# Build of the edge counts: the sources' low one-hots on GpSimd, the degrees' gathers spread over the steps

**Trace summary.** How to read it: one execution, slowest core, us unless ns; L and a number is a source line. 1 busy time by engine, 2 the same in 40 slices (tenths; PEclk the granted TensorE clock), 3 DMA queues, 4 the chain that set the end, 5 groups by cost and what they waited for, 6 DMA issues and landing times. The chain is left out here.

```text
span 4111.4 us, 48381 instructions
## 1 busy us (share of the span) xinstructions
PE 3250.7 (79%) x16837; PEld 2070.6 (50%) x16837; DVE 1833.7 (45%) x4853; ACT 1447.5 (35%) x2705; POOL 489.8 (12%) x500
## 2 busy tenths in 40 slices
PE   2888758679999589999999999999855445345898
PEld 1233435446666355565565565555433345344565
DVE  5999232389886623111111211111133443444895
ACT  2656101158888522111111111110112223422697
POOL 3000000000000000000000000000014777760000
PEclk9999878779999799999999999999975555555799
DMA  3444414101010122110211211111114221110310
GB/s 103 129 142 147 158 57 168 65 40 65 33 37 1 70 114 108 72 76 25 94 58 53 80 48 77 56 72 52 38 31 111 51 50 44 29 26 3 134 61 16
DMA packets 115723, 287.15 MB, mean 70 GB/s; under 512 B 29960, under 2 KB 89097, under 8 KB 106038
## 3 DMA queue, kind: packets, MB, share of 16 engines
q1 hardware_dynamic: 92766, 261.08, 17.1%
q0 software_dynamic: 22576, 21.37, 2.6%
q10 hardware_dynamic: 144, 1.61, 0.1%
HBM read 231.26 MB, written 52.68 MB: 69 GB/s over the span
## 5 line engine op out<-in xcount | busy, mean ns | idle before, releaser
L2122 PE MATMUL psum<-gate_adj,parts 128*128 128x384 f16 (+1 forms) x5400 | 908.4, 330 | 20.4 <-PEq L133 13.5
L2122 PEld LDWEIGHTS psum<-gate_adj,parts 128*128 128x128 bf16 x5400 | 527.1, 98 | 396.5 <-issue 29.9
L1766 PE MATMUL psum<-gat_h,gat_pair 128*128 128x129 f32 (+1 forms) x3750 | 598.5, 301 | 47.9 <-DVE gat_pair L1622 29.5
L1766 PEld LDWEIGHTS psum<-gat_h,gat_pair 128*128 128x128 f32 (+1 forms) x3750 | 480.9, 198 | 187.3 <-DVE gat_pair L1622 162.6
L1185 POOL DMA_INDIRECT edge_rows<-edge_table,src_idx x440 | 429.4, 976 | 227.3 <-issue 133.8
L1622 DVE SCALAR_TENSOR_TENSOR gat_pair<-gat_above,gat_adj 128x384 f32<-128x384 f32 (+2 forms) x525 | 327.8, 624 | 171.9 <-ACT gat_above L1688 160.2
L1688 ACT ACTIVATE gat_above<-psum,gat_as 128x384 f32<-128x384 f32 (+2 forms) x525 | 331.8, 632 | 103.4 <-PE psum L1754 94.2
L2198 DVE SCALAR_TENSOR_TENSOR gate_work<-psum,bhh,gate_work 128x384 f32<-128x384 f32 (+1 forms) x80 | 50.1, 626 | 694.8 <-PE psum L2085 664.7
L1679 ACT ACTIVATE psum<-gat_ad_rows,gat_as 128x384 f32<-128x384 f32 (+2 forms) x525 | 335.1, 638 | 17.4
L1578 DVE SCALAR_TENSOR_TENSOR gat_acc<-gat_adj,gat_q,gat_acc 128x384 f32<-128x384 f16 (+2 forms) x497 | 329.1, 679 | 0.0
L1396 PE MATMUL psum<-edge_rows,edge_hot 128*128 128x81 f32 x880 | 190.4, 418 | 95.4 <-DVE edge_rows L1308 95.4
(11 more groups left out here) (439 smaller groups left out, 3487.6 us busy)
## 6 DMA issues: line engine op xcount, KB each, us to landing
gate_adj<-adj SPq DMA_DIRECT2D x35, 2400.0 KB, 8.1
adj<-count_stage SPq DMA_DIRECT2D x403, 100.0 KB
gcn_adj<-adj SPq DMA_DIRECT2D x14, 2400.0 KB, 8.2
gat_adj<-adj SPq DMA_DIRECT2D x6, 3200.0 KB, 10.0
gat_adj<-adj SPq DMA_DIRECT2D x6, 2400.0 KB, 13.8
edge_place<-row_scratch SPq DMA_DIRECT2D x40, 352.0 KB
gate_adj<-adj SPq DMA_DIRECT2D x5, 2800.0 KB, 9.1
edge_rows<-edge_table,src_idx POOLq DMA_INDIRECT x440, 2.4
```

The source lines that it names most:

```text
L1766: mm = e.matmul(ps[0:p, b, a:a + D + 1], pair[:, g % 2, i * P:i * P + p], h1[:, hi, h, :], start=hi == 0 and i % 3 == 0, stop=hi == NT - 1 ...
L2122: mm = e.matmul(ps[:, f, 0:hi - lo], now[:, t, m, f, :], cols[:, i % 2, 0:(hi - lo) // W, t * W:(t + 1) * W], start=t == 0 and m == 0, sto ...
```

**Starting point.**

- time, median of 3: 4122.36 us (4114.11 to 4123.09)
- the profiled execution, its span: 4113.33 us, 4111.4 us
- first and last start of a hot on VectorE (L729): 77.8 us, 416.2 us, so 338.4 us apart
- 806 hots (L729), 806 lows (L730): 261.9 us and 203.3 us busy
- 403 evictions on ScalarE (L786): 197.1 us busy
- DVE, ACT, PE, POOL busy from 300 to 350 us: 49.69, 31.95, 43.70, 0.00 us
- degree work on VectorE (L699, L703): 7.5 us and 7.4 us busy

**Computes.**

```python
def setup(...):
    src = jnp.concatenate([_s, _d, _loop]); dst = jnp.concatenate([_d, _s, _loop])
    _o = jnp.argsort(dst, stable=True)
    src, dst = src[_o], dst[_o]
...
def reference(x, src, dst, ...):
    edge_index = jnp.stack([src, dst])
    x = x + _L0_gnn_ref(relu(layernorm(x)), ..., edge_index)     # D^-1/2 A D^-1/2 x W
    x = x + _L1_gnn_ref(relu(layernorm(x)), edge_index, ...)
    x = x + _L2_gnn_ref(relu(layernorm(x)), edge_index, ...)
    x = x + _L3_gnn_ref(relu(layernorm(x)), edge_index, ...)
    return x
```

**Modification.** The lows of each step are made by GpSimd, with a semaphore of their own that TensorE waits for; VectorE makes the hots alone. The gathers for the degrees are issued between the lows, one every eight steps from step 3 to step 195. VectorE's degree work begins at step 240 rather than 100, and the two matmuls that belong to it come 140 steps later too.

```diff
@@ adjacency_counts
-        hots, made, evicted, again, mended = (nc.alloc_semaphore("counts_" + n) for n in (
-            "hots", "made", "evicted", "again", "mended"))
+        hots, lows, made, evicted, again, mended = (nc.alloc_semaphore("counts_" + n) for n in (
+            "hots", "lows", "made", "evicted", "again", "mended"))
...
             @block.gpsimd
             def _(e):
-                for t in range(NT):
-                    e.indirect_dma_start(out=near[:, t, :], out_offset=None, in_=dst_rows,
-                                         in_offset=bass.IndirectOffsetOnAxis(ap=node_tile[:, t:t + 1], axis=0)
-                                         ).then_inc(brought, 16)
+                for j, k in enumerate(order):
+                    b = j % HRING
+                    if j >= HRING:
+                        e.wait_ge(made, j - HRING + 1)
+                    for g in range(2):
+                        inst = e.tensor_scalar(low[:, b, g, :], iota_low[:], lowt[:, g, k:k + 1], None, ALU.is_equal)
+                    inst.then_inc(lows, 1)
+                    if j % 8 == 3 and j // 8 < NT:
+                        t = j // 8
+                        e.indirect_dma_start(out=near[:, t, :], out_offset=None, in_=dst_rows,
+                                             in_offset=bass.IndirectOffsetOnAxis(ap=node_tile[:, t:t + 1], axis=0)
+                                             ).then_inc(brought, 16)
...
             @block.vector
...
                     for g in range(2):
-                        e.tensor_scalar(hot[:, b, g, :], iota_hot[:], keyt[:, g, k:k + 1], None, ALU.is_equal)
-                        inst = e.tensor_scalar(low[:, b, g, :], iota_low[:], lowt[:, g, k:k + 1], None, ALU.is_equal)
+                        inst = e.tensor_scalar(hot[:, b, g, :], iota_hot[:], keyt[:, g, k:k + 1], None, ALU.is_equal)
                     inst.then_inc(hots, 1)
-                    if j >= 100 and j % 8 == 4:
-                        degrees((j - 100) // 8)
+                    if j >= 240 and j % 8 == 0:
+                        degrees((j - 240) // 8)
...
             @block.tensor
...
+                    e.wait_ge(lows, j + 1)
                     e.wait_ge(hots, j + 1)
...
-                    if j == 110 + 8 * (2 * parts + 1):
+                    if j == 250 + 8 * (2 * parts + 1):
                         e.wait_ge(ended, 2)
```

**Forecast.** VectorE bounded the build before (338.4 us); after the change GpSimd was to need 274 us for lows plus 32 us for gathers, 306 us, 32 us less. With a few us more hidden: 4085 us, range 4025 to 4190 us.

**After the run.** Run time went up by 4.8%.

The kernel takes 4312.74 us, median of ten runs (4296.86 to 4338.71), against 4115.49 us for the kernel before on the same chips (4104.89 to 4129.28). The ratio is 1.0483, with a 95% interval of 1.0453 to 1.0513: slower by about 4.8%. The profiled executions compared here have spans of 4300.9 us and 4111.4 us, 189.5 us apart; the medians are 197.3 us apart, and single runs of one kernel spread by 24 to 42 us.

The account below looks back on a forecast made before the run.

Parts of the forecast that it names:

- VectorE bounded the build before: Build of the kernel before: VectorE's four one-hots follow without a gap, 0.80 us a step, 338.4 us from first to last.
- VectorE, with the hots alone, would cease to be the bound: Build after the change: VectorE keeps two hots of 0.24 us spacing, 0.48 us a step.
- A low costs GpSimd 0.23 us and 0.11 us for a meeting, 0.68 us a step: Build on GpSimd: two lows a step, each 0.23 us plus 0.11 us for meeting a hot; 274 us for 403 steps.
- strongest way to slower: Build: each low waits for a whole hot and vice versa, 1.06 us a step, 427 us plus gathers; about 4240 us.
- The meetings: Build: GpSimd's lows and VectorE's hots disturb each other, charged 0.11 us a low, from hots of 0.42 against 0.32 us.
- The floor of 0.55 us a step from TensorE and ScalarE, for the best case: Build: eviction and the matmul waiting for it allow no shorter step; with undisturbed lows 222 us plus gathers, about 4015 us.
- The gathers at 1.30 us each, 32 us in all, hidden in part: Between the lows on GpSimd: 25 gathers add 32 us, partly hidden by the ring of four.
- The degree work falls into VectorE's slack: VectorE during the build: some 15 us of degree work no longer adds to the time.
- The ring of four steps: Build: the ring of four hides the gathers' 32 us only in part; a few us more may be hidden.
- slower possible (0.36): Whole kernel: slower than before by over 0.2%, chance 0.36; against faster 0.58 and within 0.2% 0.06.
- the likeliest case: Whole kernel: lows at 0.23 us plus meetings, build 306 us against 338.4 us, 32 us less; 4085 us expected.

**Why the prediction was wrong.**

The cause of the 4.8% is the price of a low, the one-hot of 128 columns, on GpSimd: 0.577 us each with VectorE idle, against 0.16 us on VectorE. Two a step make 1.15 us, more than the 0.79 us that a whole step took when VectorE made both the lows and the hots, the one-hots of 400 columns. Of the 187 us by which the build grew, GpSimd's own time explains nearly all: 806 x 0.577 = 465 us alone is 127 us more than the old build's 337.9 us; the gathers add 32 us, and what holds a low up beyond 0.577 us, the meetings with VectorE above all, adds 29 us.

- **VectorE bounded the build before.** Right. It waited for 2.3 us in all ahead of its hots, and with the lows given back to VectorE alone, the rest of the change kept, the kernel was back at the time of before (ratio 1.0013, 0.9991 to 1.0035).
- **VectorE, with the hots alone, would cease to be the bound.** Right: it sat idle for 204 us before its hots. TensorE and ScalarE were no bound either: TensorE's weight loads waited 320 us for the lows, ScalarE 309 us for TensorE.
- **A low costs GpSimd 0.23 us and 0.11 us for a meeting, 0.68 us a step.** This is the step that failed; without the gathers a step took 1.23 us. The 0.23 us was the duration of an iota of 128 elements and 0.29 us that of an affine select, single instructions at the start of the program, and I took operations that do something else as bounds for a tensor_scalar that no row showed. Measured alone, in a row of eight with VectorE idle, it is 0.577 us, 2.5 times my figure; a copy on the same data is 0.236 us and a memset 0.146 us, so operations of one engine on 128 columns lie a factor of four apart. The range from 0.23 to 0.29 us had no ground: even the "strongest way to slower" (4240 us) rested on 0.29 us and so ended below what happened.
- **The meetings.** Their existence was read rightly from the longer hot beside a gather, their price was too high: 0.037 us a low and 29 us in all, not 0.11 us (and the hots of 0.42 and 0.32 us that it came from differ by 0.10 us). With the hots left out after the first four steps the build was 23 us shorter, so 23 us are the hots' part. That VectorE had time to spare (it sat idle for 204 us before its hots) is not what kept the price small: beside an unbroken row of hots a low grew by 0.03 us too. VectorE's own lows cost more: with one low of two on GpSimd the lows started 0.60 and 0.87 us apart in turn, and a step for which VectorE needs 0.63 us undisturbed took 0.735 us.
- **The floor of 0.55 us a step from TensorE and ScalarE, for the best case.** No run tests it: GpSimd set the pace first.
- **The gathers at 1.30 us each, 32 us in all, hidden in part.** The price was right (1.27 us), the hiding was not: GpSimd was the bound, so all 32 us counted. The ring of four steps would have hidden them only if GpSimd had otherwise run ahead.
- **The degree work falls into VectorE's slack.** Right for VectorE. But the five operations of it that read two operands from SBUF (1.47 us each) also stop GpSimd, for 6 us in all, which are part of the 29 us. Around the first, at 398.9 us, three lows take 3.03 us instead of 1.75:

```profile
398.43 3.03 POOL L689 TENSOR_SCALAR count_low<-iota_low,lowt 128x128 f16<-128x128 f16 x3
```

```profile
398.89 1.48 DVE L707 TENSOR_TENSOR node_less<-node_near,node 128x1280 bf16<-128x1280 f32 x1
```

  The lows that start during the reductions of the same length that follow, with one operand, start 0.577 to 0.60 us apart.

The prediction called slower possible (0.36) and named the right engine as the question, but set the likeliest case by the cheaper of two rows that did not measure the operation. The Trainium skill, "GPSIMD Engine Reference", section "Engine selection", sends elementwise work on a tile to VectorE; on the choice of engine the runs agree, with 0.577 us against 0.163 us for the same 128 columns. The same row has GpSimd roughly at line rate for work with one input, which the runs do not bear out: a further column of this one-input operation took 2.5 ns on GpSimd and 0.26 ns on VectorE, and the measurement decides.

**What to carry to other kernels.**

Before an operation moves to another engine, price that very operation there: same instruction, same width, same kind of scalar; eight in a row in an idle stretch are enough. Then compare engine totals per step: an idle engine can take only the share that it finishes in the step's time, which here was at most one low of two. That brought nothing either (4127.7 us against 4121.3 us), by the trace because the engines disturbed each other and the gathers had no slack left. A ring evens out delays of an engine with slack, and none of the engine that sets the pace.

**What the runs showed of the hardware.**

- A tensor_scalar on GpSimd costs about 0.25 us and 2.5 ns a column (0.330, 0.577 and 1.257 us at 32, 128 and 400 columns of 16 bits). At 128 columns 32 bits take the same 0.577 us, and sum and maximum lie within 1% of the comparison. An immediate in place of the scalar in SBUF saves 0.085 us at 128 columns. On VectorE the same operation in 16 bits starts every 0.163 us at 128 columns and 0.233 us at 400.
- VectorE and GpSimd disturb each other where VectorE makes one-hots from SBUF or compares two operands there. They do not where it reads PSUM (24 lows stayed at 0.577 us and 30 VectorE operations at 0.542 us) nor where it reduces one operand from SBUF (lows at 0.576 to 0.578 us beside 1.49 us of reduction). The delays depend on how the two rows fall together: a low grew by 0.02 to 0.03 us beside dense hots and by 0.11 us beside dense lows (0.683 us in steady state), and by 0.02 and 0.29 us in turn where VectorE mixed them. The Trainium skill, "SBUF — State Buffer", section "Who interferes with whom", tells of a shared port pair that VectorE's two-port modes and GpSimd hold against each other; the PSUM run agrees with it. It has the second engine wait for the whole instruction of the first; of the hots and lows the runs show less than that (beside a dense row of lows of 0.577 us, two hots in a row took 0.60 us instead of 0.47), while two-operand work of 1.47 us did hold a low up for 1.2 to 1.3 us in the changed kernel.
- The granted clock of TensorE was on the mean 0.99 of the full 2.4 GHz from 105 to 350 us in the kernel before, where TensorE was busy for 207 of 245 us, and 0.79 in the changed kernel, where it was busy for 169 us and waited for the lows. It cost the build next to nothing, as GpSimd waited for TensorE for 1.4 us in all.
